# Softmax denominators: thirty pairs of products with ones, or a running sum on GpSimd and one fp32 product a chunk

**Profile.** One profiled execution on the slowest core, in us unless ns is written; L12 is line 12 of the kernel. 1 busy time (PEld: TensorE's weight loads), 2 busy tenths in 40 slices (PEclk: granted clock), 3 DMA queues, 4 the chain that ended last, 5 costly groups with the idle time before them and its releaser, 6 DMA issues.

```text
span 622.9 us, 7890 instructions
## 1 busy us (share of the span) xinstructions
PE 548.1 (88%) x2783; PEld 459.1 (74%) x2783; DVE 462.6 (74%) x985; ACT 424.4 (68%) x652; POOL 20.1 (3%) x39
## 2 busy tenths in 40 slices
PE   5678676699999499999999999999999989999970
PEld 2436443589999378888778867777788889999870
DVE  6999988787876478989999799999788470202066
ACT  2498998577576978688776879997973374333334
POOL 1000000000000000000000000000000022011200
PEclk9988878699999879999999999999999999999977
DMA  8200000700000800000000310000001200000005
GB/s 223 21 2 1 2 0 2 284 21 2 1 0 1 303 2 0 1 1 0 1 1 2 132 37 1 1 1 1 2 0 68 67 1 1 2 2 1 0 1 164
DMA packets 12372, 21.04 MB, mean 34 GB/s; under 512 B 2492, under 2 KB 5734, under 8 KB 12331
## 3 DMA queue, kind: packets, MB, share of 16 engines
q1 hardware_dynamic: 12331, 20.51, 10.4%
HBM read 17.95 MB, written 2.56 MB: 33 GB/s over the span
## 4 chain that ended last, share of the span: by engine, by line
PE 60%; DVE 18%; issue 10%; ACT 9%; POOL 1%; DMA 1%; POOLq 0%; SPq 0%; ACTq 0%; DVEq 0%
PE ps L1631 11%; PE ps L1633 11%; PE ps L1632 11%; PE ps L1591 3%; PE ps L1593 3%; PE ps L1592 3%; PE ps L1606 3%; PE ps L1666 2%; PE ps L1667 2%; DVE oh_key L1067 2%; DVE weighed L1055 2%; DVE duo L1241 1%; DVE bl L1275 1%; ACT pen L426 1%; DVE oh_src L1060 1%
## 5 line engine op out<-in xcount | busy, mean ns | idle before, releaser
L1631 PE MATMUL ps<-wh,bh 128*125 128x512 f32 x360 | 148.0, 411 | 10.1 <-DVE wl L1265 6.3
L1633 PE MATMUL ps<-wh,bl 128*125 128x512 f32 x360 | 143.3, 398 | 0.0
L1632 PE MATMUL ps<-wl,bh 128*125 128x512 f32 x360 | 143.2, 398 | 0.0
L1631 PEld LDWEIGHTS ps<-wh,bh 128*125 128x125 f32 x360 | 67.7, 188 | 27.1 <-DVE wl L1265 8.3
L1633 PEld LDWEIGHTS ps<-wh,bl 128*125 128x125 f32 x360 | 67.7, 188 | 17.2
L1632 PEld LDWEIGHTS ps<-wl,bh 128*125 128x125 f32 x360 | 67.7, 188 | 14.6
L1481 PE MATMUL ps<-oh_key,oh_src 125*128 125x230 f16 (+24 forms) x315 | 56.2, 296 | 21.2 <-ACT oh_src L696 13.4
L841 ACT ACTIVATE wh<-ps 128x512 fp32r<-128x512 f32 x46 | 27.5, 598 | 51.0 <-PE ps L1633 49.7
L1481 PEld LDWEIGHTS ps<-oh_key,oh_src 125*128 125x128 f16 x315 | 27.5, 110 | 41.3 <-DVE oh_key L1067 33.3
L1275 DVE TENSOR_TENSOR bl<-duo,bh 128x1250 fp32r<-128x1250 f32 x36 | 52.4, 1454 | 0.9 <-ACT bh L849 0.9
L1265 DVE TENSOR_TENSOR wl<-ps,wh 128x512 fp32r<-128x512 f32 x46 | 31.6, 686 | 26.2 <-ACT wh L841 26.0
(11 more groups left out here) (178 smaller groups left out, 1138.5 us busy)
## 6 DMA issues: line engine op xcount, KB each, us to landing
raw<-in_L_gnn_spline_w SPq DMA_DIRECT2D x5, 2048.0 KB, 7.9
x_f<-in_x SPq DMA_DIRECT2D x1, 2240.0 KB
base<-in_L_gnn_base_w SPq DMA_DIRECT2D x6, 256.0 KB, 8.8
out<-x_f SPq DMA_DIRECT2D x2, 672.0 KB
w_st<-in_L_gnn_W SPq DMA_DIRECT2D x1, 1024.0 KB, 8.9
w1f<-in_L_gnn_W SPq DMA_DIRECT2D x1, 1024.0 KB, 5.2
w2f<-in_L_gnn_W SPq DMA_DIRECT2D x1, 1024.0 KB, 5.2
out<-x_f SPq DMA_DIRECT2D x2, 448.0 KB
```

The source lines that it names most:

```text
L1631: pe.matmul(o, high, wh[q % 2][:, :], start=start, stop=False)
L1632: pe.matmul(o, high, wl[q % 2][:, :], start=False, stop=False)
L1633: last = pe.matmul(o, low, wh[q % 2][:, :], start=False, stop=stop)
```

**Old kernel.**

| what | before |
|---|---|
| median of 3 runs, us | 624.67 (624.05 to 625.08) |
| profiled execution, time / span, us | 624.65 / 622.9 |
| granted TensorE clock, mean | 0.952 |
| PE busy | 548.1 us (88%), 2783 instructions |
| VectorE (DVE) busy | 462.6 us (74%), 985 instructions |
| ScalarE (ACT) busy | 424.4 us (68%), 652 instructions |
| GpSimd (POOL) busy | 20.1 us (3%), 39 instructions |

**Task.**

```python
# layer 0: attention over edges, then a spline layer
e = leaky_relu(s[row] + t[col], 0.2)
m = segment_max(e, row)
ex = exp(e - m[row])
den = segment_sum(ex, row)                    # the denominators
att = ex / den[row]
agg = segment_sum(att[:, None] * h[col], row)
out = silu(agg) @ base_w.T + einsum('nip,oip->no', basis(agg), spline_w)
x = layernorm(x + out)
# layer 1: sum over neighbours, two-layer perceptron, batch norm
h = segment_sum(x[src], dst) + x
h = relu(h @ W1 + b1) @ W2 + b2
h = (h - mean) * rsqrt(var + 1e-5) * gamma + beta
x = layernorm(x + h + x)
```

**Change tried.** GpSimd adds up the ten weighted tiles of a chunk in fp32, in one tile `p_total`, and TensorE multiplies ones by that sum once a chunk, in fp32, in the middle of the chunk's last tile. The thirty pairs of products with ones are gone. VectorE's clip of the denominators, their two inversions and the scaling are placed later in the turns of the next chunk. The hidden low parts of the perceptron move from GpSimd to VectorE. Three small constants of the edge stage move into a region that is reused later.

```diff
--- before.py
+++ after.py
@@ -195,9 +195,6 @@
         ident = keep("ident", [128, 128], F32)
         ones = keep("ones", [128, 128], F32)
         ones_r = keep("ones_r", [128, 128], R32)
-        ec = keep("ec", [P, 2, KC], F32)
-        nil = keep("nil", [P, 128], F16)
-        ident_h = keep("ident_h", [P, 128], F16)
         st = keep("st", [P, 2, J], F32)
         wa = keep("wa", [128, 2, FT], F32)
         mx = keep("mx", [P, J], F32)
@@ -208,6 +205,7 @@
         knot = keep("knot", [128, PAIRS + 2], F32)
         eps = keep("eps", [128, 1], F32)
         rden = keep("rden", [128, W], F32)
+        p_total = keep("p_total", [P, W], F32)
         spare = keep("spare", [128, 1], F32)
         cols = keep("cols", [128, 4, FT], F32)
         stats = keep("stats", [P, J, 6], F32)
@@ -264,9 +262,10 @@
              ("base3", [128, FT, 128], F32), ("raw3", [128, FT, 1024], F32),
              ("wh1", [128, F], R32), ("wl0", [128, F], R32)],
             [("x1_parts", [P, 2, 2, HALF, F], R32)])
-        (key, key_all, hi_of, start_of, off_start, viol, wab, agg, zt) = region(
+        (ec, nil, ident_h, key, key_all, hi_of, start_of, off_start, viol, wab, agg, zt) = region(
             "place_6", 20096,
-            [("key", [P, KC], F32), ("key_all", [P, KC], F32), ("hi_of", [P, KC], F32),
+            [("ec", [P, 2, KC], F32), ("nil", [P, 128], F16), ("ident_h", [P, 128], F16),
+             ("key", [P, KC], F32), ("key_all", [P, KC], F32), ("hi_of", [P, KC], F32),
              ("start_of", [P, KC], F32), ("off_start", [P, KC], F32), ("viol", [P, 4], F32), ("wab", [P, 2, F], F32)],
             [("agg", [128, FT, NP], F32)],
             [("zt", [128, FT, NP], F32)])
@@ -339,6 +338,7 @@
         p_hi = sem("p_hi")
         p_lo = sem("p_lo")
         p_used = sem("p_used")
+        p_summed = sem("p_summed")
         den_sum = sem("den_sum")
         den_read = sem("den_read")
         rden_ready = sem("rden_ready")
@@ -636,17 +636,19 @@
             pool.wait_ge(wa_ready, 2 * FT)
             pool.memset(crc[:, :, N:], 0).then_inc(padded, 1)
 
-            def hidden_low(c, t):
-                pool.wait_ge(a1_hi, c * FT + t + 1)
-                at_least(pool, m2_sum, c)
-                pool.tensor_tensor(a1l[:, t, :], a1[:, t, :], a1h[:, t, :].bitcast(F32),
-                                   ALU.subtract).then_inc(a1_lo, 1)
+            for q in range(CH * J):
+                c, j = q // J, q % J
+                total = p_total[:, :]
+                pool.wait_ge(p_ready, q + 1)
+                at_least(pool, p_summed, q)
+                if j == 0:
+                    at_least(pool, den_sum, c)
+                    pool.tensor_copy(total, wk[:, q % 5, :]).then_inc(p_summed, 1)
+                else:
+                    pool.tensor_tensor(total, total, wk[:, q % 5, :], ALU.add).then_inc(p_summed, 1)
 
             for j in X1_LOW_POOL:
                 split_x1(pool, j, x1_lo)
-            for c in range(CH):
-                for t in range(FT):
-                    hidden_low(c, t)
 
         @block.scalar
         def _(act):
@@ -771,6 +773,7 @@
                     act.wait_ge(row_ready, len(ROUNDS) if c else 1)
                     act.wait_ge(slopes, 1)
                 at_least(act, p_lo, q - 4)
+                at_least(act, p_summed, q - 4)
                 at_least(act, merged, q - 2)
                 act.activation(wk[:, q % 5, :], s_b[:, chunk(c)], ACT.Exp, bias=st[:, 1, j:j + 1])
                 act.activation(ek[:, q % 3, :], m_b[:, chunk(c)], ACT.Exp, bias=tl[:, j:j + 1]).then_inc(exped, 1)
@@ -1184,7 +1187,7 @@
 
             def normalise(q):
 
-                c, t = q // J - 1, q % J - 4
+                c, t = q // J - 1, q % J - 5
                 if c >= 0 and 0 <= t < FT:
                     dve.wait_ge(rden_ready, 2 * (c + 1))
                     dve.wait_ge(agg_taken, c * FT + t + 1)
@@ -1214,10 +1217,10 @@
             def denominators(q):
 
                 c, j = q // J - 1, q % J
-                if c >= 0 and j == 0:
+                if c >= 0 and j == 2:
                     denominator(c)
-                if c >= 0 and j in (1, 2):
-                    invert(c, j - 1)
+                if c >= 0 and j in (3, 4):
+                    invert(c, j - 3)
 
             for j in range(EARLY_X):
                 x_low_part(j)
@@ -1353,11 +1356,20 @@
 
             mlp_low(0)
 
+            def hidden_low(c, t):
+                dve.wait_ge(a1_hi, c * FT + t + 1)
+                at_least(dve, m2_sum, c * FT)
+                dve.tensor_tensor(a1l[:, t, :], a1[:, t, :], a1h[:, t, :].bitcast(F32),
+                                  ALU.subtract).then_inc(a1_lo, 1)
+
             def batch_stats(c, tiles):
                 for t in tiles:
                     dve.wait_ge(z_ready, c * FT + t + 1)
                     dve.bn_stats(bstats[:, t, c, :], zt[:, t, c * W:c * W + widths(c)]).then_inc(bn_stat, 1)
             for c in range(CH):
+                if c:
+                    for t in range(FT):
+                        hidden_low(c - 1, t)
                 with dve.If(general != 0):
                     for j in range(J):
                         dve.wait_ge(wide_hi, c * J + j + 1)
@@ -1373,6 +1385,8 @@
                     mlp_low(1)
                 else:
                     batch_stats(c - 1, range(FT))
+            for t in range(FT):
+                hidden_low(CH - 1, t)
 
             def norm_z(t, h):
                 half = slice(h * HW, (h + 1) * HW)
@@ -1571,20 +1585,22 @@
             pe.wait_ge(consts_v, 1)
             pe.wait_ge(zm_row, len(ROUNDS))
             pe.wait_ge(last_taken, len(ROUNDS))
+            def sum_denominator(c):
+
+                pe.wait_ge(p_summed, (c + 1) * J)
+                at_least(pe, den_read, c - 1)
+                pe.matmul(ps[:, DEN_BANKS[c], 0:W], ones[0:P, :], p_total[:, :],
+                          start=True, stop=True).then_inc(den_sum, 1)
+
             for q in range(CH * J):
                 c, j = q // J, q % J
                 pe.wait_ge(p_lo, q + 1)
                 if c == 0:
                     pe.wait_ge(x_lo_ready, j + 1)
                 start, stop = j == 0, j == J - 1
-                if start and c == CH - 1:
-                    pe.wait_ge(den_read, c - 1)
-                den = ps[:, DEN_BANKS[c], 0:W]
-                pe.matmul(den, ones_r[0:P, :], ph[:, q % 2, :], start=start, stop=False)
-                last = pe.matmul(den, ones_r[0:P, :], pl[:, q % 2, :], start=False, stop=stop)
-                if stop:
-                    last.then_inc(den_sum, 1)
                 for t in range(FT):
+                    if j == J - 1 and t == 2:
+                        sum_denominator(c)
                     if start and c:
                         pe.wait_ge(agg_taken, (c - 1) * FT + t + 1)
                     o, part = ps[:, t, 0:W], slice(t * 128, (t + 1) * 128)
```

**Forecast.** TensorE was taken to bound the softmax from 132.63 to about 203 us. Fewer products -9.9, fp32 products +2.1, new stalls +0.6 and the perceptron -1.3 summed to -8.5 us, so 616.2 us, range 613.5 to 619.0.

**After the run.** The edit hardly moved the run time (+0.33%).

The changed kernel takes 627.51 us (median of 5 runs, 626.66 to 628.26) against 625.06 us before (median of 5, 624.05 to 626.85): a ratio of 1.0033, 95% interval 1.0019 to 1.0048. It is slower by 2.45 us, where 616.2 us was forecast. The profiled execution after took 628.26 us, the slowest of its five, so the trace shows a somewhat larger loss than the medians: spans of 626.4 and 622.9 us.

The account below looks back on a forecast made before the run.

Parts of the forecast that it names:

- TensorE is the limit from 132.63 us to the end of the softmax: Softmax: TensorE's chain is unbroken from 132.63 to about 203 us, about 26 of 30 tiles; before that VectorE holds it up.
- in the four tiles ahead of that the change costs and saves nothing: Softmax, first four tiles, before TensorE's chain becomes unbroken: nothing counted for the products taken away.
- Two products less in each of 26 tiles save 9.9 us: Softmax stretch bound by TensorE: 26 tiles, two products fewer each, 0.19 us a product, saving 9.9 us.
- three fp32 products cost 2.1: Softmax, TensorE: three added fp32 products of 418 columns, about 0.7 us each at full clock, cost 2.1 us.
- 0.6 us of new stalls: Softmax: VectorE falls behind a little, with two inversion halves of 1.46 us in neighbouring turns; estimated cost 0.6 us in all.
- GpSimd's addition runs beside them: Softmax: GpSimd's add takes 1.07 us, under half a turn, its buffer wanted only five tiles later; no cost counted.
- 1.3 us in the perceptron, once: Perceptron: the last low part, on the chain, takes VectorE 0.59 us against GpSimd's 1.07; 1.3 us saved, once.
- The row of 1.04 us: Perceptron, profile before: 1.04 us taken as the time until the last low part's signal frees TensorE.
- The strongest way to end slower: Softmax: GpSimd and VectorE slow one another, turns grow from 2.66 to 3.0 us, 26 turns add 8.8; 632 us; slower 0.05.

**Why the prediction was wrong.**

The forecast was 616.2 us, a gain of 8.5 us; the kernel took 627.51 us, 2.45 us more than before. **The cause is that GpSimd's additions and VectorE's passes with two operands in SBUF exclude one another.** An addition needs 0.92 us, and a two-operand pass that VectorE starts meanwhile waits for its end: a merging pass of 0.58 us took 1.48 us. With the additions left out, and all else of the change kept, the kernel took 618.87 us, so they cost 8.6 us. With each replaced by an instruction that writes a constant and reads nothing, it took 619.11 us. With additions of half the width the longest merging passes took 1.02 us and the kernel 619.04 us. Put alone beside the old kernel, the additions made it 4.1 us slower.

At the end of the softmax the changed kernel was 5.9 us behind the old one in the two traces, and 5.0 us of that were there by the end of the first of three chunks (0.5 at its start). There VectorE has the rows and the features' low parts to prepare besides, and TensorE waited 5.1 us for those low parts, where it had waited 0.9 us. Behind the longest wait, 2.38 us, its granted clock was 0.53 and 0.62 for 4 us, which cost about 1.4 us more (an estimate). The fall is in both traces with full additions in the softmax (one trace of each kernel); in those with none, with constants and with half additions the clock is 1.00 from 136 to 140 us. In the other two chunks the additions ate up what the fewer products gave: the mean turn of VectorE, from one tile's weighing pass to the next, was 2.73 us before, 2.83 us after and 2.53 us with the additions left out.

The Trainium skill, "SBUF — State Buffer", section "Who interferes with whom", states this rule: a VectorE instruction with two SBUF inputs contends with a GpSimd instruction that reads SBUF, not with one that only writes it, and the port pair that the two share is an exclusive lock: whoever issues first has it for the whole instruction, and the other blocks. The trace agrees: the merging pass of 1.48 us beside an addition, none over 0.595 us beside the constants, and an addition of 0.92 us beside an inversion, which has one input.

Point by point:

- *TensorE is the limit from 132.63 us to the end of the softmax, and in the four tiles ahead of that the change costs and saves nothing.* The first half was right for the old kernel. But VectorE had only 0.56 us of idle time in a turn of 2.68 us, so it could take no addition of 0.92 us. With the change such a turn became 2.92 us, TensorE needed 2.3 (12 products of 0.19 us), and VectorE was the limit. The second half was wrong: by the seventh tile's weighing pass (133.49 before, 136.54 after) the kernel was 3.05 us behind.
- *Two products less in each of 26 tiles save 9.9 us, three fp32 products cost 2.1.* The price of the fp32 product was right: the chain has 0.70 us for one (two records, 152.59 to 153.29 us). The saving could be had only while TensorE leads.
- *VectorE's passes fit into TensorE's turn, with 0.6 us of new stalls, and GpSimd's addition runs beside them.* This is the step that failed, and what stood in its place is the 8.6 us that the additions cost. It counted VectorE's work by the passes' own durations and let the addition run beside them for nothing, because it took "under half a turn". Whether it fitted into the turn was asked of GpSimd's time, not of VectorE's. Even without the additions the term was too small: the softmax then ended at 198.09 us, 5.25 us earlier than before, where 9.9 - 2.1 - 0.6 = 7.2 was counted. In the second chunk the two inversions of 1.38 us in neighbouring turns put VectorE on the chain (156.97 to 163.2 us): three turns took 7.93 us (155.19 to 163.12 us), where TensorE's 36 products need 6.8. At 1.1 us a chunk, an estimate, that is 2.2 us in two chunks, about what was missing.
- *1.3 us in the perceptron, once.* VectorE does the last low parts faster, as said; the trace has 0.88 us. The row of 1.04 us was read as the wait until a signal frees TensorE, but the timeline has the fourth tile's low part there, right behind the third's: 2.10 us for the two on GpSimd, 1.10 us for the two on VectorE, so 1.0 us was all there was to save. On its own the move measured a ratio of 0.999 (0.9975 to 1.0004).
- *The strongest way to end slower was that the two engines slow one another, at 632 us, with a chance of 0.05.* That mechanism is what happened, and single turns took 2.92 us, close to the 3.0 assumed for 26 turns. Its sum was too dear by some 4 us: turns with an inversion hide the addition, so the mean turn of the last two chunks was 2.83 us, and 1.3 us were given back behind the softmax. That it came so near is in part luck, as most of the loss arose in the first chunk, with the low clock in it, which it did not name. Its chance was far too low: no row of the profile before had GpSimd busy in the softmax, so nothing in it spoke for a free overlap.

The 1.3 us given back in the spline stage are not explained. In its first 6 us the granted clock was 0.79 before (204 to 210 us) and 1.00 after (209.9 to 215.9 us), with 13 products and 19 in the same 3.29 us of busy time. But the clock does not settle it: from the end of the softmax to the stage's last product with a low part it took 288.6 us before and 287.3 us after, and 286.9 us with the half additions, where the clock of the first 6 us was 0.84. The cause stays open.

**What to carry to other kernels.**

Work moved to an idle GpSimd is free only if VectorE, in the same stretch, has slack for the whole of it, or runs passes that read a single tile, as the inversion did here; count each GpSimd instruction that reads SBUF as if VectorE did it. If it must meet two-operand passes, make it short enough that the turn stays near the leading engine's: at half the width the same 27 additions cost 0.2 us of time (619.04 us against 618.87 without them). And before taking work off the limiting engine, add up the runner-up's turn, in each part of the stage: here it had 0.56 us left in a late turn, and in the first chunk it led in part already.

**What the runs showed of the hardware.**

- Waiting shows as busy time. The blocked merging pass is recorded as 1.48 us of VectorE work, and the addition that waited for a scaling as 1.38 us of GpSimd work, against 0.92 us at its shortest, with VectorE idle or at an inversion. A group's mean (878 ns) hides that the median pass is untouched at 588 ns.
- VectorE's long passes shrank from 1.48 to 1.02 us when the addition was halved from 418 to 209 columns (0.92 to 0.55 us at its shortest), so the block follows the addition's length.
- A GpSimd copy, which reads one tile, blocks too: beside one a merging pass took 0.92 us in place of 0.59.
- TensorE, held up for 2.38 us in the first chunk, was at a granted clock of 0.53 and 0.62 in the next 4 us, its products 0.35 us apart in place of 0.19.
- GpSimd's writes of 418 columns, 448 ns each, delayed none of VectorE's merging passes (595 ns at most) and low parts (598 ns at most).
- An fp32 product of 125 x 128 with 418 columns shows as two records and takes 0.70 us at full clock, against 0.19 us for one in the reduced fp32 format: as much as 3.7 of them.
